# GNN megakernel on one core: the pair sums of the adjacency build go through a fixed ring, and the weights are applied on ScalarE

### Which function is being tuned?

```python
def _L1_gnn_ref(x, edge_index, edge_weight, ...):
    row, col = edge_index                      # src, dst
    h = x @ W_in + b_in
    for l in range(3):
        msgs = edge_weight[:, None] * h[col]
        pooled = segment_sum(msgs, row, num_segments=3125) + h    # = (A + I) h
        hid = relu(_bn_train(pooled @ W1[l] + b1[l], g1[l], be1[l]))
        h = relu(_bn_train(hid @ W2[l] + b2[l], g_out[l], b_out[l]))
    return h
x = layernorm(x + L0(x)); x = layernorm(x + L1(x)); x = layernorm(x + L2(x)); x = layernorm(x + L3(x))
```

### What was edited?

The running sum no longer lives in a slot that belongs to its window. Use `u` writes slot `u % 16` of a ring, from slot `(u - 1) % 16` times a 0/1 mark plus the product, so all of VectorE's addresses are constants and it loads no registers. Every use is then stored, 816 stores instead of 400: the last use of a window to the window's rows, every other one to spare rows behind the matrix. SyncE takes the destination row from a register, eight of which are loaded at a time. `pick_lo` is made one use at a time, 12 uses ahead, in a ring of 16; the multiplication by the weights moves from GpSimd (one instruction a batch) to ScalarE (eight instructions a batch, in place). The table of rows replaces three tables in `first_table`, where 16 small matmuls go.

```diff
-CRING = 8
-FLIGHT = 4
-QUAD = 4
+CRING = 16
...
-assert USES % BATCH == 0 and USES % 2 == 0 and CCH * CPC == EC and all((s * HI_MUL) >> HI_SHIFT == s // WLO for s in range(NPAD))
+assert USES % CRING == 0 and USES % BATCH == 0 and USES % 2 == 0 and CCH * CPC == EC and all((s * HI_MUL) >> HI_SHIFT == s // WLO for s in range(NPAD))
...
-        ("list_by_dst", [LROWS, REC]), ("adjacency", [NWIN * P, WLO]),
+        ("list_by_dst", [LROWS, REC]), ("adjacency", [(NWIN + CRING) * P, WLO]),
...
-        use_slot = sb("slot_of_use", [1, USES], I32)
-        use_turn = sb("turn_of_use", [1, USES // QUAD], I32)
-        win_end = sb("end_of_window", [1, NWIN], I32)
+        use_row = sb("row_of_use", [1, USES], I32)
...
-        use_i = sb("use_i", [1, USES], I32, pre)
+        use_dest = sb("use_dest", [1, USES], F32, pre)
+        use_last = sb("use_last", [1, USES], F32, pre)
+        spare = sb("spare", [1, USES], F32, pre)
...
-                pool.wait_ge(s_pool, 7)
+                nc.gpsimd.iota(spare[:, :], [[0, USES // CRING], [1, CRING]], NWIN, channel_multiplier=0,
+                               allow_small_or_imprecise_dtypes=True).then_inc(s_pool, 1)
+                pool.wait_ge(s_pool, 8)
...
-    sb, adj_d, list_dst_d, use_win, use_slot, use_turn, win_end, iota, iota_use = (
-        v[n] for n in ("sb", "adj_d", "list_dst_d", "use_win", "use_slot", "use_turn", "win_end", "iota", "iota_use"))
-    SETS = 4
+    sb, adj_d, list_dst_d, use_win, use_row, iota, iota_use = (
+        v[n] for n in ("sb", "adj_d", "list_dst_d", "use_win", "use_row", "iota", "iota_use"))
+    SETS, LRING, LEADING = 4, 16, 12
...
-        pick_lo = sb("pick_lo", [P, SETS, BATCH, WLO], F32, own)
+        pick_lo = sb("pick_lo", [P, LRING, WLO], F32, own)
...
-        names = ("s_off", "s_near", "s_hi", "s_lo", "s_prod", "s_run", "s_stored", *(f"s_out{i}" for i in range(FLIGHT)))
+        names = ("s_off", "s_near", "s_hi", "s_lo", "s_prod", "s_run", *(f"s_out{i}" for i in range(CRING)))
...
-                (s_off, s_near, s_hi, s_lo, s_prod, s_run, s_stored, *s_out), block):
+                (s_off, s_near, s_hi, s_lo, s_prod, s_run, *s_out), block):
...
-            @block.gpsimd
-            def _(pool):
-                for q in batches:
-                    pool.wait_ge(s_near, q + 1)
-                    at = pick_hi[:, q % SETS, :, :]
-                    of = weight[:, q * BATCH:(q + 1) * BATCH].rearrange("p (u a) -> p u a", a=1).broadcast_to([P, BATCH, P])
-                    nc.gpsimd.tensor_tensor(at, at, of, ALU.mult).then_inc(s_hi, 1)
+                    act.wait_ge(s_near, q + 1)
+                    for i in range(BATCH):
+                        u = q * BATCH + i
+                        nc.scalar.activation(pick_hi[:, q % SETS, i, :], pick_hi[:, q % SETS, i, :], ACT.Copy,
+                                             scale=weight[:, u:u + 1]).then_inc(s_hi, 1)
...
-                    pe.wait_ge(s_hi, u // BATCH + 1)
-                    pe.wait_ge(s_lo, u // BATCH + 1)
+                    pe.wait_ge(s_hi, u + 1)
+                    pe.wait_ge(s_lo, u + 1)
...
-                    nc.tensor.matmul(sums[u % BANKS][:, 0:WLO], pick_hi[:, n, i, :], pick_lo[:, n, i, :],
+                    nc.tensor.matmul(sums[u % BANKS][:, 0:WLO], pick_hi[:, n, i, :], pick_lo[:, u % LRING, :],
...
-                def columns(of_use, q, n):
-                    return of_use[:, q * BATCH:(q + 1) * BATCH].rearrange("p (u a) -> p u a", a=1).broadcast_to([P, BATCH, n])
-                def numbers(row, n):
-                    return row[:, 0:n].rearrange("p (a n) -> p a n", a=1).broadcast_to([P, BATCH, n])
-                def mark(q):
-                    if q >= SETS:
-                        dve.wait_ge(s_prod, (q - SETS + 1) * BATCH)
-                    nc.vector.tensor_tensor(pick_lo[:, q % SETS, :, :], columns(lo, q, WLO), numbers(iota_lo, WLO),
+                def mark(u):
+                    if u >= LRING:
+                        dve.wait_ge(s_prod, u - LRING + 1)
+                    nc.vector.tensor_scalar(pick_lo[:, u % LRING, :], iota_lo[:, :], lo[:, u:u + 1], None,
...
-                mark(0)
-                mark(1)
-                for q in range(USES // QUAD):
-                    if q * QUAD % BATCH == 0 and q * QUAD // BATCH + 2 in batches:
-                        mark(q * QUAD // BATCH + 2)
-                    slots = v["load_numbers"](dve, use_slot[0:1, q * QUAD:(q + 1) * QUAD], CRING - 1)
-                    turn, = v["load_numbers"](dve, use_turn[0:1, q:q + 1], NWIN)
-                    dve.wait_ge(s_stored, turn)
-                    for u, slot in enumerate(slots, q * QUAD):
-                        dve.wait_ge(s_prod, u + 1)
-                        if u:
-                            dve.wait_ge(s_run, u)
-                        at = run[:, bass.ds(slot, 1), :].rearrange("p a l -> p (a l)")
-                        nc.vector.scalar_tensor_tensor(at, at, same[:, u:u + 1], sums[u % BANKS][:, 0:WLO],
-                                                       ALU.mult, ALU.add).then_inc(s_run, 1)
+                for u in range(LEADING):
+                    mark(u)
+                for u in range(USES):
+                    dve.wait_ge(s_prod, u + 1)
+                    if u >= CRING:
+                        dve.wait_ge(s_out[u % CRING], 16 * (u // CRING))
+                    if u:
+                        dve.wait_ge(s_run, u)
+                    nc.vector.scalar_tensor_tensor(run[:, u % CRING, :], run[:, (u - 1) % CRING, :], same[:, u:u + 1],
+                                                   sums[u % BANKS][:, 0:WLO], ALU.mult, ALU.add).then_inc(s_run, 1)
+                    if u + LEADING < USES:
+                        mark(u + LEADING)
...
-                def report(w):
-                    sp.wait_ge(s_out[w % FLIGHT], 16 * (w // FLIGHT + 1))
-                    sp.sem_inc(s_stored, 1)
-                sp.sem_inc(s_stored, CRING)
-                for w0 in range(0, NWIN, 4):
-                    ends = v["load_numbers"](sp, win_end[0:1, w0:w0 + 4], USES)
-                    for w, end in enumerate(ends, w0):
-                        if w >= FLIGHT:
-                            report(w - FLIGHT)
-                        sp.wait_ge(s_run, end)
-                        sp.dma_start(adj_d[w * P:(w + 1) * P, :], run[:, w % CRING, :]).then_inc(s_out[w % FLIGHT], 16)
-                for w in range(NWIN - FLIGHT, NWIN):
-                    report(w)
+                for u0 in range(0, USES, 8):
+                    rows_ = v["load_numbers"](sp, use_row[0:1, u0:u0 + 8], NWIN + CRING - 1)
+                    for u, row in enumerate(rows_, u0):
+                        sp.wait_ge(s_run, u + 1)
+                        sp.dma_start(adj_d.rearrange("(n p) l -> n p l", p=P)[bass.ds(row, 1), :, :].rearrange("a p l -> (a p) l"),
+                                     run[:, u % CRING, :]).then_inc(s_out[u % CRING], 16)
+                for i in range(CRING):
+                    sp.wait_ge(s_out[i], 16 * (USES // CRING))
...
-        begins = ps.enter_context(nc.psum_tensor("begins", [P, WPT, 32], F32))
...
-            for j in range(WPT):
-                last = nc.tensor.matmul(begins[0:1, j, 0:NT], v["ahead_f"][:, j:j + 1], v["ident"][0:NT, 0:NT],
-                                        start=True, stop=True)
...
-            use_win, iota_use = v["use_win"], v["iota_use"]
+            use_win, use_last, use_dest, iota_use = (v[n] for n in ("use_win", "use_last", "use_dest", "iota_use"))
...
-            win_end = v["win_end"][:, :].rearrange("a (t j) -> a t j", j=WPT)
-            begin = begins[0:1, :, 0:NT]
-            last(nc.vector.tensor_copy(win_end[:, :, 0:WPT - 1], begin[:, 1:WPT, :].rearrange("a j t -> a t j")))
-            last(nc.vector.tensor_copy(win_end[:, 0:NT - 1, WPT - 1], begin[:, 0, 1:NT]))
-            last(nc.vector.memset(win_end[:, NT - 1, WPT - 1:WPT], USES))
-            last.step(nc.vector.tensor_copy(v["use_i"][:, :], use_win[0:1, :]))
-            last(nc.vector.tensor_scalar(v["use_slot"][:, :], v["use_i"][:, :], CRING - 1, None, ALU.bitwise_and))
-            last.step(nc.vector.tensor_scalar(v["use_turn"][:, :], use_win[0:1, :].rearrange("a (q i) -> a q i", i=QUAD)[:, :, QUAD - 1],
-                                              1.0, None, ALU.add))
+            last(nc.vector.memset(use_last[0:1, USES - 1:USES], 1.0))
+            last.step(nc.vector.tensor_tensor(use_last[0:1, 0:USES - 1], use_win[0:1, 1:USES], use_win[0:1, 0:USES - 1], ALU.subtract))
+            last.step(nc.vector.tensor_tensor(use_dest[:, :], use_win[0:1, :], v["spare"][:, :], ALU.subtract))
+            last.step(nc.vector.tensor_tensor(use_dest[:, :], use_dest[:, :], use_last[:, :], ALU.mult))
+            last.step(nc.vector.tensor_tensor(v["use_row"][:, :], use_dest[:, :], v["spare"][:, :], ALU.add))
...
```

### What did one profiled run look like?

How to read it: one execution, slowest core, us unless ns; L and a number is a source line. 1 busy time by engine, 2 the same in 40 slices (tenths; PEclk the granted TensorE clock), 3 DMA queues, 4 the chain that set the end, 5 groups by cost and what they waited for, 6 DMA issues and landing times. The chain is left out here.

```text
span 4706.8 us, 62663 instructions
## 1 busy us (share of the span) xinstructions
PE 3329.4 (71%) x12462; PEld 2054.4 (44%) x12548; DVE 2093.8 (44%) x6114; ACT 1546.5 (33%) x5396; POOL 1612.7 (34%) x1661
## 2 busy tenths in 40 slices
PE   1266666665777777777699999999866666566663
PEld 1244444443455444555445545545533334344432
DVE  3155555555777777777500200200434433533334
ACT  0054444442777777777400200200410000300002
POOL 1322222222333434343100000000067777377774
PEclk9676666666877888787799999999877776777676
DMA  3211111111222222222143243243033333233332
GB/s 90 44 35 47 47 46 46 47 46 61 58 57 55 59 57 58 58 56 56 63 156 123 99 145 121 95 145 125 18 106 105 104 105 105 74 105 104 104 105 89
DMA packets 237699, 378.74 MB, mean 80 GB/s; under 512 B 58124, under 2 KB 152438, under 8 KB 237174
## 3 DMA queue, kind: packets, MB, share of 16 engines
q0 software_dynamic: 72208, 190.78, 14.4%
q1 hardware_dynamic: 157283, 186.11, 12.2%
q10 hardware_dynamic: 8064, 0.23, 0.1%
HBM read 321.99 MB, written 54.99 MB: 80 GB/s over the span
## 5 line engine op out<-in xcount | busy, mean ns | idle before, releaser
L522 PE MATMUL total_g<-gathered_sums,select_sums 128*128 128x256 f32 x1856 | 733.0, 551 | 450.1 <-DVE select_sums L534 164.3
L507 POOL DMA_INDIRECT gathered_sums<-node_table,slot_node_sums x928 | 880.5, 949 | 363.8 <-issue 261.4
L1069 PE MATMUL dense<-adj_tiles,acc 128*128 128x512 f32 (+1 forms) x2100 | 810.8, 548 | 8.8 <-DMA adj_tiles<-adjacency 8.8
L941 PE MATMUL adj<-pick_lo,pick_hi 128*128 128x200 f32 x1632 | 574.2, 496 | 316.8 <-DVE run L974 294.6
L522 PEld LDWEIGHTS total_g<-gathered_sums,select_sums 128*128 128x128 f32 x1856 | 462.7, 271 | 719.7 <-issue 344.8
L1425 POOL DMA_INDIRECT gathered<-z_table,slot_node x464 | 445.3, 960 | 695.2 <-ACT slot_node L1432 615.6
L941 PEld LDWEIGHTS adj<-pick_lo,pick_hi 128*128 128x128 f32 x1632 | 372.5, 268 | 518.5 <-issue 465.4
L1069 PEld LDWEIGHTS dense<-adj_tiles,acc 128*128 128x128 f32 x2100 | 399.6, 191 | 414.9 <-issue 288.1
L1531 PE MATMUL total<-gathered,select 128*128 128x261 f32 x928 | 367.0, 534 | 254.5 <-ACT gathered L1468 247.2
L974 DVE SCALAR_TENSOR_TENSOR run<-run,same_window,adj 128x200 f32 x816 | 344.7, 422 | 374.0 <-PE adj L941 159.0
L547 DVE TENSOR_TENSOR acc<-total_g,acc 128x256 f32 x464 | 197.3, 425 | 657.6 <-PE total_g L522 653.6
(11 more groups left out here) (244 smaller groups left out, 3732.3 us busy)
## 6 DMA issues: line engine op xcount, KB each, us to landing
adj_tiles<-adjacency SPq DMA_DIRECT2D x60, 1280.0 KB, 5.7
adj_tiles<-adjacency SPq DMA_DIRECT2D x45, 960.0 KB, 4.9
adjacency<-run SPq DMA_DIRECT2D x400, 100.0 KB, 1.6
gathered_sums<-node_table,slot_node_sums POOLq DMA_INDIRECT x928, 2.7
gathered<-z_table,slot_node POOLq DMA_INDIRECT x464, 2.8
z_table<-big POOLq DMA_DIRECT2D x5, 667.5 KB, 8.2
node_table<-big SPq DMA_DIRECT2D x5, 640.0 KB
node_table<-acc SPq DMA_DIRECT2D x5, 640.0 KB
```

The costliest lines, as they stand in the source:

```text
L507: pool.indirect_dma_start(gathered[:, r, j, 0:D], None, node_d, bass.IndirectOffsetOnAxis(ap=slot_node[:, r, j:j + 1], axis=0)).then_inc(s ...
L522: last = nc.tensor.matmul(total[g][:, 0:D], select[:, r, j, :], gathered[:, r, j, 0:D], start=b == 0, stop=b == BPG - 1)
L941: nc.tensor.matmul(sums[u % BANKS][:, 0:WLO], pick_hi[:, n, i, :], pick_lo[:, n, i, :], start=True, stop=True).then_inc(s_prod, 1)
L1069: last = nc.tensor.matmul(sums[(j % 2) * KC + f][:, 0:n], acc[:, t, f * P:(f + 1) * P], a_buf[:, k % ABUF, t % TSET, 0:n], start=t == 0, s ...
```

### What were the times without the change?

| what | value |
| --- | --- |
| time, median of 3 | 4709.39 us (4706.98 to 4714.42) |
| the profiled execution: its time, its span | 4708.4 us, 4706.8 us |
| mean granted TensorE clock over the span | 0.788 |
| busy: PE, PEld, DVE, ACT, POOL | 3329.4, 2054.4, 2093.8, 1546.5, 1612.7 us |
| loop over the 816 uses: first and last start of its matmul (L941) | 259.0 and 1139.9 us |
| stores `adjacency<-run` | 400 of 100 KB, 1.6 us to landing |

### What happened to the run time?

The edit saved 3.8% of the run time.

| what | before | changed |
| --- | --- | --- |
| time, median | 4710.26 us (4706.98 to 4714.42, 4 runs) | 4530.87 us (4525.2 to 4543.37, 4 runs) |
| ratio to before | | 0.9622, 95% interval 0.9601 to 0.9644 |
| span of the profiled execution, mean granted clock | 4706.8 us, 0.788 | 4528.7 us, 0.806 |
| first and last sum of the loop (start) | 260.3 and 1147.6 us | 257.7 and 950.1 us |
| start of the last store | 1148.1 us | 961.6 us |

The kernel is 179 us faster. All of it comes from the loop: its last store starts 186.5 us earlier. About 8 us are given back behind it (178.1 us are left at the end of the span), 4 us of that in the first layer, whose code is the same.

A forecast was written before the change was run, and what follows sets the result against it. VectorE was taken to bound the old loop, SyncE the new: 816 x 0.86 = 702 us, 181 us less than 883, so 4709 - 181 = 4528, taken as 4530 us; 8 times in 10 between 4445 and 4635 us.

The forecast's parts named there:

- what bounds the old loop: Loop over 816 uses, 1.08 us each: VectorE, busy some 0.65 us; the remaining 0.43 us is register loads and waits.
- loads ahead of every four pairs: VectorE in the old loop: register loads before every four uses, with the waits behind them, take 0.43 us a use.
- the new limit: Changed loop: SyncE, loading row numbers and issuing stores, sets the pace at about 0.86 us a use.
- SyncE's time: Changed loop, eight uses: 8 x 0.6 us for stores plus 2.1 us makes 6.9 us, 0.86 us a use.
- the pause with the eight loads: SyncE between groups of eight stores: 2.1 us, estimated from 1.96 us to load four numbers and turn a loop.
- another loop of SyncE: Source of the estimate: three stores issued 0.63 us apart, then 1.96 us to load four numbers and turn the loop.
- ScalarE was put at 0.79 us a pair: ScalarE in the changed loop, eight more instructions a batch: 6.3 us a batch, 0.79 us a use, close behind SyncE.
- VectorE was estimated at about 0.7 us a pair: VectorE in the changed loop: sum of 0.42 us and mark of 0.3 to 0.35 us, with some overlap.
- The mark: VectorE's compare of 200 columns in the changed loop: 0.3 to 0.35 us, estimated from 0.29 us for 128 columns.
- TensorE's 0.70 us a pair: TensorE in the loop: busy 574.2 us for 816 uses, 0.70 us each.
- the loop alone: Loop over 816 uses: 883 to 702 us, 181 us less; work on the tables gains a few microseconds at most.
- The rival in which SyncE costs over 1.1 us a pair: Changed loop: eight loaded numbers cost twice four and each store waits; 4765 us at 1.15 us; slower, chance 0.06.

### Why was the prediction right?

The main cause: register loads left VectorE, which had set the pace of the loop over 816 pairs at 1.09 us each; SyncE, loading one row number a pair and issuing the stores, sets the new pace at 0.86 us. The loop's last store starts 186.5 us earlier, and the kernel takes 4530.87 us in place of 4710.26 us, at a ratio of 0.9622.

- VectorE was named as what bounds the old loop, by its register loads and waits rather than by its arithmetic. Putting unused register loads back on it, and nothing else, raised the time by 133 us to 4663.87 us. So most of the 179 us is theirs; everything else in the change together, with the loads left in, is worth 46 us, and was not tried piece by piece. The old trace says the same: ahead of one sum in eight VectorE stood idle for 1.99 us on average, at its loads, against 0.22 us ahead of an ordinary sum, 180 us in all. The forecast counted loads ahead of every four pairs, but every second group of them ran beside the 1.82 us compare that makes `pick_lo` for eight pairs and cost almost nothing. An estimate from these figures (887.3 us from the first to the last sum, less 1.77 us in eight pairs): with the loads alone taken away VectorE would need 887.3 / 102 - 1.77 = 6.9 us for eight pairs, as much as SyncE now needs. That was not run. The other part of VectorE's idle time, about 0.21 us ahead of most sums for the sum before, is filled in the new loop by a mark (the compare of 0.32 us that makes `pick_lo` for one pair).
- SyncE was named as the new limit. That held: storing to fixed rows with no row loads took 4411.5 us, moving every second group of eight stores, with its row loads, to GpSimd took 4426.27 us, and loading the rows twice took 4781.31 us. The bytes were the same in all three, so transport is not it, although the trace of the changed kernel writes VectorE's wait, 204.7 us, down as one for a DMA.
- SyncE's time was forecast as 6.9 us for eight pairs, and it measured (961.6 - 258.3) / 102 = 6.9 us, but that is luck: two errors cancel. The stores are 0.515 us apart, not 0.6 us, and the pause with the eight loads is 2.79 us, not 2.1 us. The forecast took both from another loop of SyncE, which brings the edge list in (those transfers were no stores) and loads four numbers a turn. The pause was the term to be careful with, as loading eight numbers costs 2.5 us (2.46 us by the time of the kernel with double loads, 2.53 us by its loop). Taken by the trace, a group typically repeats after 6.75 us, and now and then a slower store, up to 1.70 us, brings the mean to 6.9 us.
- ScalarE was put at 0.79 us a pair, close behind. It measured 0.73 us where it was the limit (busy 537 of 540 us, with stores to fixed rows). The order is right. With the weights put back on GpSimd the time stayed where it was, 4536.64 us.
- VectorE was estimated at about 0.7 us a pair; it needs 0.57 us. The mark was sized well (0.317 us for 0.3 to 0.35 us), but a sum and a mark overlap by 0.08 us at each end. Nothing hung on this while SyncE set the pace.
- TensorE's 0.70 us a pair was no fixed price: with stores to fixed rows its matmuls were busy 390.9 us in all, 0.48 us a pair, at a granted clock of 0.83 in place of 0.65.
- The forecast counted the loop alone (181 us) and nothing behind it. The loop gained 186.5 us, and about 8 us were given back in unchanged code, so that the forecast of 4530 us was met to 1 us only because these two nearly cancel as well. From the last store to the end it took 3558.8 us before and 3567.2 us after, and 3552 to 3581 us in the other kernels run here. Why is open; it was not tried.
- The rival in which SyncE costs over 1.1 us a pair was real in mechanism and only its size was absent: with the rows loaded twice, 9.4 us for eight pairs, 1.18 us each, made the kernel slower than before (4781.31 us).

### What carries over to other kernels?

An index that is loaded into a register costs its engine's sequencer about 0.3 us each here (2.5 us for eight), without any busy time in the profile; take it off the engine that sets the pace, and then count the same price on the engine that gets it. Look also at what runs beside it: behind a compare of 1.82 us a group of loads left 0.25 us of idle time, and with nothing long beside it 1.95 us. When a wait for "DMA" appears, compare the landing time (1.7 us) with the age of the buffer (16 pairs, 14 us): if it is far shorter, the queue's issuer is late. Here a second queue (4426.27 us) or no loads (4411.5 us) helped, with the bytes unchanged. Before moving work to an idle GpSimd, look at what VectorE does at the same time.

### What did the runs show of the hardware?

A VectorE compare of 200 columns (one input in SBUF, 0.31 us) that starts during a GpSimd multiplication of 128x1024 took 1.73 us and ended 0.1 us after it. This was seen with the weights multiplied on GpSimd and the stores going to fixed rows, so that SyncE did not set the pace: it came to 148 us of VectorE's time, and the kernel took 4445.27 us in place of 4411.5 us with the weights on ScalarE. Moving the weights to ScalarE is worth nothing while SyncE sets the pace, and 34 us once it doesn't. The Trainium skill, page "SBUF — State Buffer", section "Who interferes with whom", lists `tensor_scalar` among the VectorE operations that can contend with GpSimd, and says "Issue order, not op shape, decides who blocks"; this trace agrees, with GpSimd ahead by 0.28 us and VectorE blocked until its end. The compares of the old kernel, for eight pairs at a time, kept their 1.82 us in the median: only 2 of the 102 ran beside a multiplication of GpSimd, and one of these took 2.77 us. The sums, which read one input from SBUF and one from PSUM, kept their 0.42 us also where they started during a multiplication (297 of them).

TensorE's granted clock went up when the loop got tighter: over 300 to 840 us it was 0.65 before, 0.77 after, 0.83 with stores to fixed rows and 0.88 with the weights on GpSimd besides. Two single microseconds of the kernel before show the two levels, 2.4 GHz (1.00) and 1.2 GHz (0.50); the columns are the stretch and its length, the busy time of PE, PEld, DVE, ACT and POOL with counts, the granted clock, the DMA share and GB/s. Before it fell TensorE had run in bursts of 2.5 and 2.9 us, with stops of 1.6 and 1.8 us ahead of them:

```profile
706.00:707.00 1.00, 0.93 (x4) 0.48 (x4) 0.79 (x2) 1.00 (x5) 1.00 (x1) 1.00 0.00 0
708.00:709.00 1.00, 0.83 (x3) 0.30 (x2) 0.00 (x0) 0.00 (x0) 0.00 (x0) 0.50 0.32 102
```

The same 1632 matmuls were busy 574.2 us before, 493.4 us after and 390.9 us with stores to fixed rows. The clock alone does not set this busy time: with the weights on GpSimd besides, it was 472.8 us at the higher clock of 0.88. In none of these loops was TensorE the limit, so here a higher clock gained no time.
